# A PSUM bank as the second source of VectorE, and spline sums taken straight from gathered rows

## The chip, the cores and the metric

One core of a Trainium2 chip runs the whole program. The metric is the device time of one execution in microseconds; the kernel before was run three times, and its median is 15019.85 us (15015.09 to 15031.65).

## The reference

A graph with 6250 nodes of 64 features and 200,000 edges, sorted by destination, goes through four layers, each inside `x = layernorm(x + layer(x))`:

```python
# layer 0, edge attention with edge features
e  = leaky_relu(concat(x[src], x[dst], ef) @ W_attn + b);  m = concat(x[src], ef) @ W_ne
ex = exp(e - segment_max(e, dst)[dst]);  z = segment_sum(ex / segment_sum(ex, dst)[dst] * m, dst)
out = relu(concat(x, z) @ W_out)
# layer 1, twice, with an elu between: dot-product attention, 4 heads of 16
ft = x @ W.T;  e = (ft[src] * ft[dst]).sum(-1) / 4;  out = segment_sum(ft[src] * softmax_by_dst(e), dst)
# layer 2, twice, relu behind each: spline convolution, u one number per edge in 0..1
Z0, Z1 = x @ W[0], x @ W[1]
out = segment_sum((1 - u) * Z0[src] + u * Z1[src], dst) / count(dst) + x @ lw + b
# layer 3: h = x @ W.T; rows of src times node_vec[src], summed at the edge's other end, plus own row
```

## The kernel before

The edges are cut into tiles of 128 that have all their destinations in one block of 128 nodes; eight tiles are a chunk (`CH`), sixteen chunks a super-step (`SUPER` = 128 tiles). There are 202 chunks: twelve super-steps of 16 and a last one of 10. The program makes six passes over them: `ef` (layer 0), `dot` twice, `spline` twice, and the scatter of layer 3.

**Gathers.** Each of the first five passes first projects the nodes and writes a table to HBM. GpSimd (POOL) then gathers the row of each edge's source with one indirect DMA a tile (L524), 1616 in a pass, into slots in SBUF: 16 slots of a chunk in `ef` and `dot`, four in `spline`. The rows are 65, 64 and 128 floats wide. SyncE loads the indices of a chunk into `idxb` once the slot's old chunk has been released (`load_idx`): by VectorE's `r_dve` (and ScalarE's `r_act` in `dot`). In the last pass POOL issues 1616 indirect DMAs with addition into HBM (L542).

**Attention passes.** A super-step has a score phase and a message phase. In the score phase VectorE (DVE) builds for each chunk a one-hot of nodes by edges (`one_hot_nodes`, L1094), TensorE (PE) multiplies it (L778, L779 in `ef`, L783 in `dot`), and DVE makes the scores (L1113 and L1115, or L1122 and L1127), which ends in L1168. Then comes the segment maximum by scans (L1176 to L1197), an exponential on ScalarE (L626), and a transposition back to edges by partition: PE transposes `R` into `acc` (L809), ScalarE copies it to `S` (L630). In the message phase DVE builds the one-hot of edges by nodes for each chunk (`one_hot_edges`, L1100: `iotaF` equals `relC`), copies the exponents into `msg` (L1223) and multiplies the rows by them, one instruction a head (L1225). PE adds one-hot times message into `acc`, seven banks of PSUM (`add_chunk`, L742), between zeroing matmuls (L728, L732). DVE adds the banks to `accS` (L1237). `hot` and `msg` have two buffers, which PE gives back by `b_free`.

**Spline passes.** `linear` has the one-hot of L1100 and three more DVE instructions a chunk: `Z0` rows times `invC` = 1 - u (L1254), `Z1` rows times `uC` (L1257), and their sum (L1261). The message's 65th column is a constant one, which counts the edges.

**Scatter.** For each chunk DVE compares the keys of the edges of a tile among themselves (L1335), masks the result with the triangle `tri` (L1341), reduces it (L1344), and makes the index list `idxb` from it (L1345 to L1350), so that each index stands once in a DMA. It waits at L1350 for the DMAs of two chunks before.

Each engine has its own queue in program order; semaphores alone order the engines among each other.

Of the kernel before, what the change touches and what calls it, by code (L numbers as in the profile page):

```python
# [22 lines left out]
P = 128  # L23
BLOCKS = -(-N_NODES // P)
TILES = -(-N_EDGES // P)
CH = 8
# [18 lines left out]
TABLES = 2 * CH  # L45
assert LAST % 2 == 0 and GROUPS * GB == BLOCKS and GB * AC <= BANK
# [27 lines left out]
def gnn(nc, x_in, src_in, dst_in, u_in, eft_in, nv_in, w_ne, w_attn, b_attn, w_out,  # L74
# [7 lines left out]
    with ctx:  # L82
# [12 lines left out]
        tab128 = [dram(f"tab128_{i}", [BLOCKS * P, 2 * D]) for i in range(2)]  # L95
# [34 lines left out]
        S = sb("S", [P, 4, P])  # L130
        R = sb("R", [P, 4, P])
        Fm = sb("Fm", [P, 4, P])
        Mx = sb("Mx", [P, 4, P])
# [20 lines left out]
        prod2 = Mx[:, :, :].rearrange("p a b -> p (a b)")  # L154
# [21 lines left out]
        tri = Fm[:, 0, :]  # L176
# [31 lines left out]
        sm = ctx.enter_context(nc.psum_tensor("sm", [P, BANK], f32))  # L208

# [46 lines left out]
        e_rdy = sem("e_rdy")  # L256
        f_arg = sem("f_arg")
# [29 lines left out]
        TABS = [tab0, tab64[0], tab64[1], tab128[0], tab128[1]]  # L287
        WIDTH = {"ef": 65, "dot": D, "spline": 2 * D}
# [30 lines left out]
        def _(sp):  # L319
# [65 lines left out]
            free = {"r_dve": Tally(SLOTS), "r_act": Tally(SLOTS)}  # L385
            dots = Tally()
            for (kind, heads), table in zip(PASSES, TABS):
# [11 lines left out]
                if kind == "ef":  # L399
                    n_ev.next(GROUPS)  # L400
                relse = {"ef": [("r_dve", r_dve)], "dot": [("r_dve", r_dve), ("r_act", r_act)],
                         "spline": [("r_dve", r_dve)]}[kind]
# [59 lines left out]
                for name, _ in relse:  # L462
                    free[name].next(CHUNKS)
                dots.next({"ef": 2, "dot": 1, "spline": 0}[kind] * CHUNKS)
# [84 lines left out]
        def _(a):  # L549
# [41 lines left out]
            for li, (kind, heads) in enumerate(PASSES):  # L591
                project([xN] if li in (0, 1, 3) else [hN])
                if heads:
# [13 lines left out]
                    def super_step(s, chunks):  # L607
# [20 lines left out]
                        for q in range(pairs):  # L628
                            a.wait_ge(tr_rdy, t_tr.next())
                            A.copy(S[:, q * 2:q * 2 + nb, :].rearrange("p h e -> p (h e)"),  # L630
                                   acc[:, q, 0:nb * P]).then_inc(tr_cp, 1)

                    with loop(a, SUPERS - 1, [(t_tr, 2 * pairs), (t_e, 1), (t_f, 1)]
                              + ([(t_af, 1)] + [(t, CH * 16) for t in rows] if kind == "dot" else
                                 [(t, SCH // 2 * 16) for t in efT] + [(t_rd, SCH)])) as s:
                        super_step(s, SCH)
# [40 lines left out]
        def _(pe):  # L677
# [46 lines left out]
            def open_acc():  # L724
                pe.wait_ge(acc_free, t_acc.next())
                pe.wait_ge(p_ev, n_ev.v + 1)
                for b in range(GROUPS):
                    T.matmul(acc[:, b, :], zeroW[:, :], zeroM[:, :], start=True, stop=False)  # L728

            def close_acc():  # L730
                for b in range(GROUPS):
                    ins = T.matmul(acc[:, b, :], zeroW[:, :], zeroM[:, :], start=False, stop=True)  # L732
                ins.then_inc(acc_rdy, 1)

            def add_chunk(k0, j, rhs, cols, needs_msg):
# [3 lines left out]
                if needs_msg:  # L739
                    pe.wait_ge(msg_rdy, t_msg.next())  # L740
# [4 lines left out]

            for li, (kind, heads) in enumerate(PASSES):
# [6 lines left out]
                if heads:  # L753
# [4 lines left out]
                    cols = D + heads  # L758

                    def super_step(s, chunks):  # L760
# [46 lines left out]
                        for q in range(pairs):  # L807
                            for k in range(nb):
                                ins = T.transpose(acc[:, q, k * P:(k + 1) * P],  # L809
                                                  R[:, q * 2 + k, :], ident[:, :])  # L810
                            ins.then_inc(tr_rdy, 1)

                        pe.wait_ge(f_rhs, t_fr.next())
                        T.matmul(sm[:, 0:heads], hprev[0:heads, :], small4[0:heads, 4:4 + heads],
                                 start=True, stop=True).then_inc(f_all, 1)
                        pe.wait_ge(tr_cp, t_tc.next(2 * pairs))
                        open_acc()
                        with loop(pe, chunks // 2, [(t_hot, 2), (t_msg, 2)]) as h:
                            for j in range(2):
                                add_chunk(s * SUPER + (h * 2 + j) * CH, j,  # L820
                                          lambda r: msg[:, j, r, 0:cols], cols, True).then_inc(b_free, 1)
# [591 lines left out]
```

## Time and profile before

| | |
|---|---|
| median of three runs | 15019.85 us |
| span of the profiled execution | 15013.8 us; its own total time is not listed apart from the three runs |
| PE busy | 8143.6 us, 54% |
| DVE busy | 5527.0 us, 37% |
| ScalarE (ACT) busy | 988.4 us, 7% |
| POOL busy | 11103.7 us, 74% |
| first to last gather: ef | 198.5 to 2378 us |
| first and second dot | 2570.5 to 4798, 4926.7 to 7154 us |
| first and second spline | 7307.6 to 9456, 9543.9 to 11693 us |
| scatter DMAs | 11804.2 to 14886 us |
| granted TensorE clock | 0.512 of full speed on the mean |

The span runs from the first to the last instruction. Busy time is the union of an engine's instructions; it leaves out waits and the sequencer's own work.

### The profile page before, as it was taken

The page shows a single profiled execution, that of the slowest core. Times are in us where ns is not written, and L with a number is a line of the kernel's source. Part 1 is how long each engine was busy: PE and PEld are TensorE (multiplying, and loading weights), DVE is VectorE, ACT ScalarE, POOL GpSimd, SP SyncE. Part 2 cuts the span into 40 slices and gives each one's busy share as a digit, 9 for nine tenths or more (in the row PEclk, how much of TensorE's full clock was granted, in tenths as well). Part 3 has the DMA queues.
Part 4 walks back from the last instruction along what each step waited for, and adds up shares of the span by engine and source line. Part 5 has one row for each costly group of instructions (what it writes and reads, how often), then busy time and mean ns, then how long its engine had stood idle before and what let it go on. Part 6 is the DMA issues. An engine that isn't in the chain of part 4 may idle for free.

```text
span 15013.8 us, 155978 instructions
## 1 busy us (share of the span) xinstructions
PE 8143.6 (54%) x36062; PEld 7485.6 (50%) x36063; DVE 5527.0 (37%) x10201; ACT 988.4 (7%) x2824; POOL 11103.7 (74%) x9743
## 2 busy tenths in 40 slices
PE   3988886666666566666433333433333444444442
PEld 3777776566656556666433333333333444444442
DVE  2333333444445344444422222322222333333333
ACT  1111111000000000000000000000000000000000
POOL 4777773777776677777477777577777588888885
PEclk5555555555555555555555555555555555555555
DMA  4333331122221222222111111111111344444444
GB/s 135 70 70 74 77 77 37 43 50 50 49 48 35 50 47 46 46 46 48 41 50 50 50 50 50 47 50 50 50 50 50 57 68 70 68 69 69 68 70 109
DMA packets 950561, 874.97 MB, mean 58 GB/s; under 512 B 565876, under 2 KB 686786, under 8 KB 946364
## 3 DMA queue, kind: packets, MB, share of 16 engines
q0 software_dynamic: 492512, 427.63, 17.8%
q1 hardware_dynamic: 457947, 446.42, 10.3%
q14 instruction: 92, 0.75, 0.0%
q8 instruction: 10, 0.16, 0.0%
HBM read 778.23 MB, written 95.05 MB: 58 GB/s over the span
## 4 chain that ended last, share of the span: by engine, by line
POOL 68%; issue 21%; PE 4%; DMA 3%; DVE 2%; SPq 0%; POOLq 0%; ACT 0%; DVEq 0%; ACTq 0%
POOL ring L524 39%; POOL sums L542 14%; POOL linN L524 11%; POOL hN L524 3%; DMA sums<-ring,idxb 2%; PE acc L742 2%; PE acc L716 1%; PE acc L709 0%; DMA big<-sums 0%; PE acc L778 0%; PE acc L783 0%; DMA relrow<-rel_d 0%; POOL big L511 0%; DVE hN L1362 0%; PE acc L732 0%
## 5 line engine op out<-in xcount | busy, mean ns | idle before, releaser
L524 POOL DMA_INDIRECT ring<-tab,idxb x5728 | 6195.4, 1082 | 2434.0 <-issue 1744.1
L742 PE MATMUL acc<-msg,hot 128*128 128x65 f32 (+1 forms) x16160 | 3429.9, 408 | 2879.6 <-DVE msg L1261 2840.1
L742 PEld LDWEIGHTS acc<-msg,hot 128*128 128x128 f32 x16160 | 3337.5, 319 | 2995.6 <-issue 2995.4
L542 POOL DMA_INDIRECT sums<-ring,idxb x1616 | 2588.9, 1602 | 603.8 <-issue 439.6
L524 POOL DMA_INDIRECT linN<-tab,idxb x1776 | 1728.0, 973 | 541.3 <-issue 541.3
L783 PE MATMUL acc<-dstN,hot 128*128 x6464 | 1452.0, 423 | 857.0 <-DVE hot L1094 856.1
L783 PEld LDWEIGHTS acc<-dstN,hot 128*128 128x128 f32 x6464 | 1400.8, 331 | 924.3 <-issue 923.6
L849 PE MATMUL acc<-dstN,hot 128*128 x3232 | 741.5, 424 | 1639.9 <-DVE hot L1094 1639.9
L849 PEld LDWEIGHTS acc<-dstN,hot 128*128 128x128 f32 x3232 | 704.7, 331 | 1676.7 <-issue 1676.7
L1100 DVE TENSOR_TENSOR hot<-iotaF,relC 128x1024 f32<-128x1024 f32 x1010 | 1234.1, 1222 | 675.9 <-PE acc L742 651.6
L1254 DVE TENSOR_TENSOR msg<-ring,invC 128x512 f32<-128x512 f32 x404 | 279.7, 692 | 3039.3 <-DMA ring<-tab,idxb 3039.3
L778 PE MATMUL acc<-rhsE,efs 64*128 64x65 f32 x3232 | 1104.5, 442 | 185.8 <-DVE S L1115 70.1
L1094 DVE TENSOR_SCALAR hot<-relrow,iotaP 128x1024 f32<-128x1024 bf16 (+1 forms) x808 | 564.1, 702 | 1208.3 <-DMA relrow<-rel_d 1154.4
L778 PEld LDWEIGHTS acc<-rhsE,efs 64*128 64x128 f32 x3232 | 800.5, 306 | 221.0 <-issue 124.5
L1350 DVE CAST idxb<-Fm 128x8 int32<-128x8 f32 x202 | 38.2, 189 | 1950.8 <-DMA sums<-ring,idxb 1950.8
L860 PE MATMUL acc<-ring,big 128*128 128x64 f32 x3232 | 731.3, 421 | 0.0
L860 PEld LDWEIGHTS acc<-ring,big 128*128 128x128 f32 x3232 | 713.6, 333 | 0.0
L524 POOL DMA_INDIRECT hN<-tab,idxb x576 | 546.5, 949 | 175.5 <-issue 175.5
L1225 DVE TENSOR_TENSOR msg<-big,S 128x128 f32 (+1 forms) x1818 | 497.3, 328 | 0.0
L604 ACT COPY efs<-efs 64x128 f32 (+1 forms) x1616 | 341.3, 292 | 1601.1 <-DVEq L1117 1446.2
L1122 DVE SCALAR_TENSOR_TENSOR Fm<-acc,linN 128x512 f32<-128x512 f32 x148 | 102.1, 690 | 619.0 <-DMA linN<-tab,idxb 588.4
L779 PE MATMUL acc<-dstN,hot 128*128 x1616 | 303.4, 188 | 0.0
(234 smaller groups left out, 5046.4 us busy)
## 6 DMA issues: line engine op xcount, KB each, us to landing
relrow<-rel_d SPq DMA_DIRECT2D x808, 256.0 KB
ring<-keyR_d SPq DMA_DIRECT2D x202, 512.0 KB, 4.7
ring<-tab,idxb POOLq DMA_INDIRECT x5728, 2.5
efs<-eft_dram SPq DMA_DIRECT2D x202, 256.0 KB
linN<-tab,idxb POOLq DMA_INDIRECT x1776
sums<-ring,idxb POOLq DMA_INDIRECT x1616, 3.2
sums<-linN SPq DMA_DIRECT2D x16, 1568.0 KB, 17.5
big<-sums SPq DMA_DIRECT2D x16, 1568.0 KB, 7.0
```

Of the source, the lines that this page charges most:

```text
L524: pool.indirect_dma_start(slot(kind, j)[:, r, :], None, table, bass.IndirectOffsetOnAxis(ap=idxb[:, j, r:r + 1], axis=0)).then_inc(g_row[j ...
L542: pool.indirect_dma_start(sums_d[j * CH + r], bass.IndirectOffsetOnAxis(ap=idxb[:, j, r:r + 1], axis=0), sums_out[:, j, r * D:(r + 1) * D] ...
L604: ins = A.copy(ef[:, j % 2, r, :], efRF[:, j % 2, ds(at[r], P)])
L742: ins = T.matmul(accF[:, ds(at[r], cols)], hot[:, j % 2, r * P:(r + 1) * P], rhs(r), start=False, stop=False)
L778: T.matmul(d[:, 0:65], ef[:, j, st, :], rhsE[:, :], start=True, stop=True)
L779: ins = T.matmul(d[:, 65:68], hotB[:, j, st * P:(st + 1) * P], dstB[:, ds(o * 2, 3)], start=True, stop=True)
L783: ins = T.matmul(d, hot[:, j % 2, st * P:(st + 1) * P], dstN[:, ds(o, D)], start=True, stop=True)
L849: ins = T.matmul(acc[:, j, r * D:(r + 1) * D], hot[:, j, r * P:(r + 1) * P], dstN[:, ds(o, D)], start=True, stop=True)
L860: ins = T.matmul(acc[:, 2 + j, r * D:(r + 1) * D], same[:, j, r * P:(r + 1) * P], h_edge[:, j, r * D:(r + 1) * D], start=True, stop=True)
L1094: V.tensor_scalar(to[:, j % 2, :], relrow[:, j % 2, :], iotaP[:, 0:1], None, ALU.is_equal).then_inc(hot_rdy, 1)
L1100: V.tensor_tensor(hot[:, j % 2, :].rearrange("p (s n) -> p s n", n=P), iotaF[:, :].unsqueeze(1).to_broadcast([P, CH, P]), relC[:, ds(k0, C ...
L1225: ins = V.tensor_tensor(msg[:, j, :, q * w:(q + 1) * w], b[:, :, q * w:(q + 1) * w], ex[:, :, q:q + 1].to_broadcast([P, CH, w]), ALU.mult)
```

## The change

PSUM's eighth bank, `sm`, gets standing contents. A copy of the iota (`iotaS`) lies there from the start and is L1100's source in place of `iotaF`. In the attention passes PE transposes the exponents into it (`exP`), half a super-step of tiles at a time (`exponents(0)`, `exponents(1)`), with the new semaphore `x_rdy`; DVE reads them there, and ScalarE's copy L630 goes. All heads are multiplied in one instruction. In the scatter the chunk's keys are copied there (`keyP`) and the triangle `tri` lies there.

The spline tables hold 129 floats a row: `Z0`, a one, and `Z1 - Z0` (a subtraction on the weights, once). The message goes: since (1-u) Z0 + u Z1 = Z0 + u (Z1 - Z0), PE multiplies the gathered rows themselves, first 65 columns by the one-hot, then 64 columns by `uhot`, the one-hot times u, which DVE builds with eight `tensor_scalar` instructions a chunk. The slot is released by `b_free`, after PE. The zeroing matmuls write 476 columns of a bank for 512.

```diff
+ZW = 2 * D + 1
+USED = GB * AC
+HCH = SCH // 2
...
+        quads = sb("quads", [P, 4, 4, P])
+        S, R, Fm, Mx = (quads[:, i, :, :] for i in range(4))
+        uhot = quads[:, :, :, :].rearrange("p (j a) b c -> p j (a b c)", j=2)
...
+        HALF = SUPER // 2
+        exP = sm[:, 0:4 * HALF]
+        iotaS = sm[:, 2 * P:3 * P]
+        facP = sm[:, 3 * P:3 * P + 4]
+        tri = sm[:, 0:P]
+        keyP = sm[:, P:P + 2 * CH].rearrange("p (j s) -> p j s", j=2)
...
-                         "spline": [("r_dve", r_dve)]}[kind]
+                         "spline": [("b_free", b_free)]}[kind]
...
-                        for q in range(pairs):
-                            a.wait_ge(tr_rdy, t_tr.next())
-                            A.copy(S[:, q * 2:q * 2 + nb, :].rearrange("p h e -> p (h e)"),
-                                   acc[:, q, 0:nb * P]).then_inc(tr_cp, 1)
...
-                    T.matmul(acc[:, b, :], zeroW[:, :], zeroM[:, :], start=True, stop=False)
+                    T.matmul(acc[:, b, 0:USED], zeroW[:, :], zeroM[:, 0:USED], start=True, stop=False)
...
+            def add_rows(k0, j):
+                at = offsets(k0)
+                z = slot("spline", j)
+                pe.wait_ge(hot_rdy, t_hot.next())
+                pe.wait_ge(g_row[j], rows[j].next(CH * 16))
+                for r in range(CH):
+                    T.matmul(accF[:, ds(at[r], D + 1)], hot[:, j % 2, r * P:(r + 1) * P], z[:, r, 0:D + 1],
+                             start=False, stop=False)
+                pe.wait_ge(msg_rdy, t_msg.next())
+                for r in range(CH):
+                    ins = T.matmul(accF[:, ds(at[r], D)], uhot[:, j % 2, r * P:(r + 1) * P], z[:, r, D + 1:ZW],
+                                   start=False, stop=False)
+                ins.then_inc(b_free, 1)
...
+                    def exponents(half):
+                        hold(pe)
+                        at = slice(half * HALF, (half + 1) * HALF)
+                        for q in range(heads):
+                            ins = T.transpose(exP[:, q * HALF:(q + 1) * HALF], R[at, q, :], ident[at, at])
+                        ins.then_inc(x_rdy, 1)
...
+                        for half, n in ((0, HCH), (1, chunks - HCH)):
+                            if half:
+                                exponents(1)
+                            with loop(pe, n // 2, [(t_hot, 2), (t_msg, 2)]) as h:
...
+            link(V.tensor_copy(iotaS, iotaF[:, :]))
...
+            link(V.tensor_tensor(rhs2[:, :, D:2 * D], rhs2[:, :, D:2 * D], rhs2[:, :, 0:D], ALU.subtract))
...
-                        V.tensor_copy(st.rearrange("p (a b w) -> p a b w", b=2, w=2 * D), o4[:, :, :, 0:2 * D])
+                        V.tensor_copy(s4[:, :, :, 0:D], o4[:, :, :, 0:D])
+                        V.tensor_copy(s4[:, :, :, D + 1:ZW], o4[:, :, :, D:2 * D])
...
-                                iotaF[:, :].unsqueeze(1).to_broadcast([P, CH, P]),
+                                iotaS.unsqueeze(1).to_broadcast([P, CH, P]),
                                 relC[:, ds(k0, CH)].unsqueeze(2).to_broadcast([P, CH, P]),
...
+                    for half, n in ((0, HCH), (1, chunks - HCH)):
+                        if half:
+                            v.wait_ge(x_rdy, t_x.next())
+                            hold(v)
...
-                            for q in hd:
-                                ins = V.tensor_tensor(msg[:, j, :, q * w:(q + 1) * w], b[:, :, q * w:(q + 1) * w],
-                                                      ex[:, :, q:q + 1].to_broadcast([P, CH, w]), ALU.mult)
+                                V.tensor_tensor(msg[:, j, :, 0:D].rearrange("p s (h w) -> p s h w", w=w),
+                                                b[:, :, 0:D].rearrange("p s (h w) -> p s h w", w=w),
+                                                ex.unsqueeze(3).to_broadcast([P, CH, heads, w]),
+                                                ALU.mult).then_inc(msg_rdy, 1)
...
-                    V.tensor_tensor(m, z[:, :, 0:D], invC[:, ds(k, CH)].unsqueeze(2).to_broadcast([P, CH, D]),
-                                    ALU.mult)
...
-                    V.tensor_tensor(m, m, pv, ALU.add).then_inc(msg_rdy, 1)
+                    for r in range(CH):
+                        ins = V.tensor_scalar(uhot[:, j, r * P:(r + 1) * P], iotaS, relC[:, ds(k + r, 1)],
+                                              uC[:, ds(k + r, 1)], ALU.is_equal, ALU.mult)
+                    ins.then_inc(msg_rdy, 1)
...
+                ones_z = big[:, 0:BLOCKS * ZW].rearrange("p (b w) -> p b w", w=ZW)[:, :, D:D + 1]
+                link(V.memset(ones_z, 1.0))
...
+                    link(V.tensor_copy(keyP[:, j, :], key))
...
-                                    key.unsqueeze(2).to_broadcast([P, CH, P]), ALU.is_equal).then_inc(same_rdy, 1)
+                                    keyP[:, j, :].unsqueeze(2).to_broadcast([P, CH, P]),
+                                    ALU.is_equal).then_inc(same_rdy, 1)
```

## Rows read from the trace of the kernel before

**Rows 1.** The page: span; busy time, share and instructions by engine.
```profile
span 15013.8 us, 155978 instructions
...
PE 8143.6 (54%) x36062; PEld 7485.6 (50%) x36063; DVE 5527.0 (37%) x10201; ACT 988.4 (7%) x2824; POOL 11103.7 (74%) x9743
```

**Rows 2.** The page: the chain that ended last, shares of the span by engine.
```profile
POOL 68%; issue 21%; PE 4%; DMA 3%; DVE 2%; SPq 0%; POOLq 0%; ACT 0%; DVEq 0%; ACTq 0%
```

**Rows 3.** L524: ns min/median/max, idle, who waited; group of L542.
```profile
L524 POOL DMA_INDIRECT ring<-tab,idxb x5728: 938/944/2641, 198.5 to 11692.2; - x198
...
  issue: 2461.0, 8075
...
  DVE Fm L1122: 1091.2, 147
...
L542 POOL DMA_INDIRECT sums<-ring,idxb x1616 | 2588.9, 1602 | 603.8 <-issue 439.6 <-ACT ring L666 112.3 <-DVE idxb L1350 51.9
```

**Rows 4.** L524 by stretch: length, POOL busy (x count), clock, DMA, GB/s.
```profile
198.00:2453.00 2255.00, 1687.08 (x1616) 0.52 0.34 72
2560.00:4865.00 2305.00, 1735.14 (x1616) 0.52 0.21 47
...
7303.00:9470.00 2167.00, 1656.08 (x1616) 0.50 0.20 49
...
sum 14316.00, POOL 8469.88; mean POOL 1411.65
...
3447.00:3525.00 78.00, 62.31 (x52) 0.57 0.12 22
3525.00:3624.00 99.00, 75.53 (x78) 0.50 0.29 69
```

**Rows 5.** Timeline of a spline chunk: start us, us, engine, line, operation.
```profile
8001.60 1.22 DVE L1100 TENSOR_TENSOR hot<-iotaF,relC 128x1024 f32<-128x1024 f32 x1
...
8001.81 3.67 PE L742 MATMUL acc<-msg,hot 128*128 128x65 f32 x16 [6.99 <-DVE msg L1261]
8002.07 1.56 POOL L524 DMA_INDIRECT ring<-tab,idxb  x1 [0.30 <-issue]
```

**Rows 6.** Timeline of the end of an ef message phase.
```profile
1296.93 3.62 DVE L1237 TENSOR_TENSOR accS<-accS,acc 128x3332 f32<-128x3332 f32 x1 [7.54 <-PE acc L732]
...
1299.59 0.94 POOL L524 DMA_INDIRECT ring<-tab,idxb  x1 [0.30 <-issue]
```

**Rows 7.** Timeline of a scatter chunk, DVE and POOL.
```profile
13345.85 1.54 POOL L542 DMA_INDIRECT sums<-ring,idxb  x1 [0.31 <-issue]
13347.16 0.20 DVE L1350 CAST idxb<-Fm 128x8 int32<-128x8 f32 x1 [8.96 <-DMA sums<-ring,idxb]
13347.34 0.75 DVE L1094 TENSOR_SCALAR hot<-relrow,iotaP 128x1024 f32<-128x1024 bf16 x1
13347.70 1.80 POOL L542 DMA_INDIRECT sums<-ring,idxb  x1 [0.30 <-DVE idxb L1350]
13348.01 1.22 DVE L1335 TENSOR_TENSOR big<-ring,invC 128x1024 f32<-128x1024 f32 x1
...
13349.38 1.23 DVE L1341 TENSOR_TENSOR big<-big,Fm 128x1024 f32<-128x1024 f32 x1 [0.15 <-DVE big L1335]
...
13349.81 2.21 POOL L542 DMA_INDIRECT sums<-ring,idxb  x1 [0.30 <-issue]
```

**Rows 8.** Groups by line: count, busy us, mean ns, idle before.
```profile
L1225 DVE TENSOR_TENSOR msg<-big,S 128x128 f32 (+1 forms) x1818 | 497.3, 328 | 0.0
...
L1206 DVE TENSOR_SCALAR msg<-iotaF,small 4x128 f32<-4x128 f32 (+1 forms) x39 | 12.3, 315 | 1.4
```

**Rows 9.** Timeline of an ef score phase: ends of chunks 0, 10, 15.
```profile
1308.34 0.16 DVE L1115 TENSOR_REDUCE S<-acc 128x4 f32<-128x12 f32 x1
...
1367.01 0.16 DVE L1115 TENSOR_REDUCE S<-acc 128x4 f32<-128x12 f32 x1
...
1402.21 0.16 DVE L1115 TENSOR_REDUCE S<-acc 128x4 f32<-128x12 f32 x1
```

## What I expect, before the run

> **What bounds the kernel now.** I read the page first. GpSimd (POOL) is busy 74% of the span and every other engine less [rows 1], and the chain that ended last is 68% POOL and 21% "issue" [rows 2]. The issue time is not free time of another engine: 2461.0 us of it lie in 8075 gaps between gathers [rows 3], so 0.305 us belongs to each. The kernel is six streams of 1616 indirect DMAs, one after the other (ef, dot, dot, spline, spline, scatter), and what counts is what one DMA costs.
>
> That cost has a floor and a surplus. The shortest gather is 938 ns and the median 944 [rows 3]; with the gap that is 1.249 us, or 9.99 us for a chunk of eight and 159.9 us for a super-step of 128. By pass: ef 1687.08 us busy, dot 1735.14, spline 1656.08, each for 1616, and 8469.88 for all five [rows 4]. Floors of 1616 x 0.944 = 1525.5 leave a surplus of 162, 210 and 131, and 842 over all five. The scatter's mean is 1602 ns [rows 3] against 1.54 us for an undisturbed one [rows 7]: 1616 x 0.06 = 97 us.
>
> The timeline says where the surplus comes from. In a spline chunk a gather issued at 8002.07, while VectorE (DVE) builds the one-hot at L1100 from 8001.60 for 1.22 us, takes 1.56 us [rows 5]. It seems to need something 0.1 us after its start, gets it when the DVE instruction ends (8002.82) and then needs 0.82 us more. In the scatter the same happens behind L1341 (2.21 against 1.54) and, smaller, behind L1094 (1.80) [rows 7]. But L1237, a 3.62 us DVE instruction with one input in SBUF and one in PSUM, stretches nothing: a gather issued under it takes 0.94 [rows 6]. L1100 and L1341 have both inputs in SBUF. So I take the holder to be a DVE instruction with two SBUF tensor inputs, and also L1094, whose one input streams faster than one element a cycle.
>
> The Trainium skill agrees ("SBUF — State Buffer", practical consequences under its port table): a DVE instruction with two SBUF inputs contends with a GpSimd one that reads SBUF, one with a single SBUF input outside the two-port modes does not; rows 5 and 6 are the two sides of that. The same bullets report a probe in which a tensor_tensor did not stall a DMA; by that alone the stretches would have another cause and the time would stay near 15,020 (rival 4 below).
>
> **The change, part by part.**
>
> *Spline passes.* Per chunk three DVE instructions go (L1254, L1257, L1261), L1100's iota comes from PSUM, and eight tensor_scalars of 128 elements come. None has two SBUF tensors left. The whole surplus, 131 us a pass, goes: **-262**. Costs that hide: the eight new ones are nearest to L1225 (128 elements; 328 ns with a longer form mixed in) and L1206 (315 ns, with a per-partition scalar) [rows 8], say 0.3, so 2.4 us, and DVE has 3.6 us of work in a chunk of 9.99. It would have to be over 1.0 us each to matter. PE goes from 16 matmul records in 3.67 us [rows 5] to 32 in about 7.3, also under 9.99; its cover is 2.6 us. The gathered rows now stay in their slot until PE has read them. With four slots the index load for chunk n waits for chunk n-4: PE is done with that about one chunk's time after its last gather (landing plus 7.3), two chunks' time before the slot is wanted. At the end of a pass the second set of matmuls is bare: +3.7, less the DVE arithmetic that went; I take **+2 a pass**, +4, with the extra copies in evac_spline inside it. The added subtraction, the copies of the iota and the memset of ones are single instructions between passes: under 1 us together.
>
> *Dot passes.* Windows of one super-step show 52 gathers with 62.31 us busy in the message phase (surplus 13.2) and 78 with 75.53 in the score phase (surplus 1.9, L1094's kind) [rows 4]. Over the pass the surplus is 210/12.6 = 16.6 a super-step; 13.2/15.1 of it, 14.5, is the message phase's. L1100 and the four L1225 cause it, and both become one-SBUF-input instructions. Is POOL still the bound? DVE waited 1091 us for gathers in the two dot passes (L1122 [rows 3]), 42 a super-step, so 14.5 is well covered. The eleven full super-steps after the first give 11 x 14.4 = 158. A cost: the exponents come in halves, and the second half is transposed by PE only after its last matmul of the first, and DVE's next one-hot waits for it. PE then waits for four transposes (about 0.9 with latency), the one-hot of 1.22 [rows 5], and the copy and the product of 512 elements, at L1100's pace of 1.2 ns an element 0.6 and 0.2 more. That is a bubble of 3 to 3.5 us a super-step, hidden under POOL except in the last two, where no gathers are left to hide it: +6. **-152 a pass, -304**. Two ACT copies go too, but DVE waited there for the factor of the carry anyway: nothing. The smaller zeroing matmuls (476 columns for 512) give 0.2 us a super-step: nothing.
>
> *Ef pass.* Here POOL is only just the bound. In one super-step chunk 0 is scored at 1308.50 and chunk 10 at 1367.17: 5.87 a chunk, with DVE waiting for PE [rows 9]. At that pace chunk 15 would be scored at 1308.50 + 15 x 5.87 = 1396.5; the trace has 1402.37, because its gathers came late. So of the 162/12.6 = 12.8 us a super-step that POOL gains, PE lets 5.9 through, and the bubble is no longer hidden: with one transpose instead of four I put it at 3.0, loop turns included. Gain 11 x 2.9 = 32, less two bare bubbles: **-26**. If the bubble cost nothing it would be -65, at 4 us of bubble -13.
>
> *Scatter.* L1335 and L1341 get one PSUM input; the added copy of the key is hidden (DVE waits 8.96 us there [rows 7]). The 2.21 goes back to 1.54, the 1.80 stays (L1094). The pair comes once in two chunks: 101 x 0.67 = **-68**; the other 101 x 0.26 = 26 stays. The mean surplus of 97 bounds it above; if L1094 now meets both chunks, -42.
>
> Sum: -262 + 4 - 304 - 26 - 68 = -656. The profiled span is 15013.8 [rows 1]; its own total time is not given apart, and the median of the three runs is 6 us over the span. 15013.8 - 656 = 14357.8, plus 6: **14,364 us**.
>
> By the Trainium skill ("VectorE: DVE Perf Modes", the table of the errata section) a DVE instruction from PSUM has a fixed part 62 cycles, some 65 ns, longer than from SBUF. That would lengthen the bubble by 0.2 us and give an estimate of 14,367; no row here shows one form from both memories.
>
> **The unknown cost.** No row shows a tensor_scalar from PSUM whose two per-partition scalars lie in SBUF. Below, it holds nothing: L1206 reads its scalar from SBUF too and lies outside every stretch that I read, but runs on 1 or 4 partitions. Above, a scalar counts as a second SBUF input: then 2.4 us of every chunk hold, in pieces of 0.3. POOL would get in between pieces, as it did between L1094 and L1335 [rows 7]: L1335 has two SBUF inputs and runs to 13349.23, yet the 1.80 of the scatter issued at 13347.70 is explained by L1094's end alone (13348.09, plus 1.4). Two or three gathers a chunk would lose 0.15 us: 0.3-0.4 x 202 x 2 = +120 to +160. I take the low end, since the holding rows all have two streamed tensors.
>
> **Rivals.**
> 1. *Forecast*, 76%: the two-input hold goes, ef turns to a PE bound. 14,364, own range 14,300 to 14,420.
> 2. *The scalars hold too*, 12%: 14,364 + 140 = about 14,500.
> 3. *The spline passes gain nothing*, 5%: PE's chunk exceeds 10.6 us, or slots come free late. For it: doubled PE work at a granted clock that now gives 3.67 us a set. Against: 7.3. It needs 3.3 us of overhead a chunk. 14,364 + 262 = 14,626.
> 4. *The change doesn't do what it says*, 3%: broadcasts from PSUM hold as before. Stretches stay, three bubbles show: about 15,020. Against it: L1237, though that has no broadcast. The probe in "SBUF — State Buffer" of the Trainium skill would lead here too.
> 5. *Slower*, 4%: the table row grows from 512 to 516 bytes. If such a row makes POOL write two descriptors and a gather goes from 0.94 toward the scatter's 1.54, 3232 gathers cost up to +1939: 16,300. It decides from 656/3232 = 0.20 us a gather. Against it: rows of 256, 260 and 512 bytes share the floor of 938 to 944 ns, so length has not counted so far.
>
> The numbers: cases 1 to 3 are faster, 93%; case 4 is within 0.2% (30 us, about what this kernel's measurement can tell), 3%; case 5 slower, 4%. The range runs from 14,290 to 14,500: case 1 whole, with a freer ef pass below, and the nearer half of case 2.
>
> **What would show it.** Gathers' mean near 0.944 in the spline passes, with L1100 still 1.22 and nothing at 1.5; a spline pass of about 2,020 us from first to last gather; dot super-steps of some 163 us; ef super-steps of 170 with POOL waiting for its indices; PE busy near 0.7 in the spline slices; scatter mean 1.56. A gather median over 1.0 in spline points to case 2 or 5, PE without gaps there to case 3, stretches under L1100 to case 4. Most able to prove me wrong: the size of the ef pass's bubble and what L1094 does once its phase against the gathers has moved.

## The result, and the profile after

The changed kernel takes 14400.47 us (median of four runs, 14397.7 to 14403.39), the kernel before, run beside it, 15025.75: a ratio of 0.9586 (95% interval 0.9572 to 0.96), 4.1% less. The forecast was 14,364, the range 14,290 to 14,500. The profiled span is 14395.8 us against 15013.8.

The page of the changed kernel: span, busy time by engine, and the chain that ended last by engine.

```profile
span 14395.8 us, 171565 instructions
...
PE 9577.6 (67%) x42643; PEld 8939.0 (62%) x42644; DVE 5771.2 (40%) x11242; ACT 962.0 (7%) x2759; POOL 10275.4 (71%) x9743
...
POOL 57%; issue 19%; PE 16%; DVE 3%; DMA 3%; SPq 0%; POOLq 0%; ACT 0%; DVEq 0%; ACTq 0%
```

Against [rows 1, 2]: POOL's busy time is down by 828.3 us, its share of the chain from 68% to 57%, and PE has come into the chain with 16%. PE is busier by 1434 us, with the second product of the spline passes.

The most telling view is one that cuts the span at the first DMA of each pass. Columns: stretch, its length, POOL's busy time and count of instructions, granted TensorE clock, DMA share, GB/s. First the kernel before, then the changed one; the order is ef, dot, dot, spline, spline, scatter.

```profile
198.50:2570.50 2372.00, 1687.08 (x1617) 0.52 0.32 69
2570.50:4926.70 2356.20, 1735.15 (x1617) 0.52 0.21 46
4926.70:7307.60 2380.90, 1734.59 (x1617) 0.52 0.21 46
7307.60:9543.90 2236.30, 1656.06 (x1616) 0.50 0.20 49
9543.90:11804.20 2260.30, 1656.98 (x1616) 0.50 0.19 49
11804.20:15013.80 3209.60, 2588.93 (x1616) 0.50 0.46 74
```

```profile
198.40:2581.80 2383.40, 1536.32 (x1616) 0.51 0.32 68
2581.80:4788.90 2207.10, 1562.29 (x1616) 0.52 0.22 49
4788.90:7020.40 2231.50, 1563.35 (x1617) 0.52 0.22 49
7020.40:9127.90 2107.50, 1524.75 (x1616) 0.50 0.24 53
9127.90:11256.90 2129.00, 1524.79 (x1616) 0.50 0.24 52
11256.90:14395.80 3138.90, 2519.11 (x1616) 0.50 0.47 75
```

Differences of the lengths: ef **+11.4**, dot -149.1 and -149.4, spline -128.8 and -131.3, scatter -70.7, sum -617.9. In spline and scatter a pass gains what POOL's busy time loses, within 4 us. In dot it gains 149 of 173 us: the matmuls of eleven super-steps come 14.3 us sooner each (162.96 us for 177.25 in the first dot pass), and the rest of the pass, where no gather is left to wait for, is 8 us longer. In ef it is 150.8 us less of busy gathers, and 11.4 us more of time.

Gathers by table (shortest, median, longest ns; stretch), then three groups by line (count, busy us and mean ns, idle before):

```profile
L533 POOL DMA_INDIRECT ring<-tabS,idxb x3232: 939/944/962, 7020.4 to 11144.0; - x191
L533 POOL DMA_INDIRECT ring<-tab,idxb x2496: 939/944/1346, 198.4 to 6823.1; - x192
```

```profile
L551 POOL DMA_INDIRECT sums<-ring,idxb x1616 | 2519.1, 1559 | 604.9 <-issue 440.2 <-ACT ring L671 112.9 <-DVE idxb L1384 51.8
...
L1136 DVE TENSOR_TENSOR hot<-sm,relC 128x1024 f32<-128x1024 f32 x1010 | 1236.3, 1224 | 3428.9 <-PE acc L761 2502.4 <-PE acc L746 679.2 <-PE sm L786 224.0
...
L1293 DVE TENSOR_SCALAR quads<-sm,relC,uC 128x128 f32<-128x128 f32 x3232 | 1063.0, 401 | 0.0
```

The median of 944 is that of [rows 3]; in the spline passes (`tabS`, rows of 516 bytes) the longest is now 962, where it was 1609 in these passes before (the 2641 of [rows 3] lies in a dot pass). L551 is the scatter's DMA, 1559 ns for 1602. L1136 is the one-hot that was L1100: 1224 ns, as before. L1293 is the one-hot times u, 401 ns each.

The timeline of a spline chunk, as [rows 5]:

```profile
8000.59 3.67 PE L757 MATMUL acc<-ring,hot 128*128 128x65 f32 x16 [3.07 <-DMA ring<-tabS,idxb]
...
8004.06 3.62 PE L761 MATMUL acc<-ring,quads 128*128 128x64 f32 x16
...
8007.81 0.94 POOL L533 DMA_INDIRECT ring<-tabS,idxb  x1 [0.30 <-issue]
8007.83 1.23 DVE L1136 TENSOR_TENSOR hot<-sm,relC 128x1024 f32<-128x1024 f32 x1 [6.39 <-PE acc L761]
...
8008.97 2.63 DVE L1293 TENSOR_SCALAR quads<-sm,relC,uC 128x128 f32<-128x128 f32 x8
8009.06 0.94 POOL L533 DMA_INDIRECT ring<-tabS,idxb  x1 [0.30 <-issue]
```

Both gathers take 0.94, the second under the eight L1293. But the first was issued 0.02 us ahead of L1136, and such a gather isn't stretched in e3 either, where the operand is back in SBUF; so this pair alone doesn't show that the hold is gone. Elsewhere in the spline passes a gather is issued behind the start of the one-hot:

```profile
7038.93 1.23 DVE L1136 TENSOR_TENSOR hot<-sm,relC 128x1024 f32<-128x1024 f32 x1 [14.38 <-PE acc L761]
...
7039.13 0.94 POOL L533 DMA_INDIRECT ring<-tabS,idxb  x1 [0.30 <-issue]
```

There are 131 gathers issued between 0.05 us behind the start of L1136 and 0.15 us ahead of its end, and all of them take 940 to 947 ns. In the kernel before 402 gathers were issued so under L1100; all took 1498 to 1609 ns and ended 0.81 to 0.83 us behind the end of L1100. PE's two sets take 3.67 and 3.62 us, and it waits for gathers between chunks: spline stays bound by POOL.

The scatter, as [rows 7]:

```profile
12765.25 0.76 DVE L1130 TENSOR_SCALAR hot<-relrow,iotaP 128x1024 f32<-128x1024 bf16 x1
12765.62 1.79 POOL L551 DMA_INDIRECT sums<-ring,idxb  x1 [0.30 <-DVE idxb L1384]
...
12766.20 1.22 DVE L1368 TENSOR_TENSOR big<-ring,sm 128x1024 f32<-128x1024 f32 x1
12767.58 1.22 DVE L1375 TENSOR_TENSOR big<-big,sm 128x1024 f32<-128x1024 f32 x1 [0.16 <-DVE big L1368]
...
12767.72 1.54 POOL L551 DMA_INDIRECT sums<-ring,idxb  x1 [0.31 <-issue]
```

The DMA under L1375 takes 1.54 (2.21 before); the one under L1130, the tensor_scalar that was L1094, still takes 1.79.

Now the pass that missed. The timeline between the halves of an ef message phase:

```profile
1096.16 2.34 PE L746 MATMUL acc<-msg,hot 128*128 128x65 f32 x10
...
1098.43 0.36 PE L786 MATMUL sm<-ident,quads 64*128 64x64 f32 x1
1099.40 1.22 DVE L1136 TENSOR_TENSOR hot<-sm,relC 128x1024 f32<-128x1024 f32 x1 [5.59 <-PE sm L786]
...
1100.61 0.68 DVE L1266 TENSOR_TENSOR msg<-big,sm 128x512 f32 x1
...
1101.42 1.97 PE L746 MATMUL acc<-msg,hot 128*128 128x65 f32 x8 [2.63 <-DVE msg L1266]
```

PE ends the first half at 1098.50 (1096.16 + 2.34; the row before has the transpose at 1098.43), and multiplies again at 1101.42: 2.9 us, where in the kernel before the matmuls ran on without a gap. The size is the 3.0 of the prediction. What was not in the prediction stands in the clock. First the kernel before, at the start of a first half and over the rest of it; then the changed kernel: the same super-step, in the same pieces, and in the last row the whole first half two super-steps later. Columns: stretch, length, PE busy and count, granted clock, DMA share, GB/s.

```profile
1068.50:1072.00 3.50, 3.50 (x27) 0.84 0.10 19
1072.00:1075.50 3.50, 2.64 (x24) 1.00 0.50 97
1075.50:1079.00 3.50, 3.28 (x19) 0.63 0.17 28
1079.00:1092.80 13.80, 13.80 (x67) 0.50 0.12 19
```

```profile
1070.90:1074.40 3.50, 3.50 (x17) 0.50 0.26 63
1074.40:1077.90 3.50, 3.50 (x18) 0.50 0.35 72
1077.90:1098.50 20.60, 20.60 (x98) 0.50 0.16 26
1420.10:1444.20 24.10, 23.11 (x130) 0.64 0.22 38
```

Before, the zeroing matmuls still ran at 0.50; about 1 us into the half PE was granted the full 2.4 GHz (1.00) for some 7 us, and the half was over after 24.2 us. In the changed kernel the same half shows the granted 0.50, which is 1.2 GHz, from its first matmul on, and lasts 27.6; two super-steps later the full clock is granted again and the half lasts 24.1. Of the twelve full super-steps of ef, 8 had the short half before (22.9 to 24.7 us) and 2 have it after.

POOL, which bound this pass before, now waits in it for index loads, since VectorE, which itself waits for PE to free `hot` and `msg`, gives the slots back late. The gathers of the ef pass, idle time by what ended it (us, times):

```profile
  issue: 487.0, 1598
  DMA idxb<-idx_d: 195.0, 18
```

126.1 us of the second row is the wait ahead of the first gather, which the kernel before has as well. The other 17 waits, 69 us, are new: 64 of it are five of 10.4 to 14.6 us, one a super-step from 1495 us on.

### The profile page after: what moved, and what is told of

It is laid out like the page before. It is cut to its first block, busy times and chain, and to the rows that moved or that the text cites. A ratio compares the mean times of both kernels' runs of the same rounds, so it can differ in the third digit from the quotient of the medians.

```text
span 14395.8 us, 171565 instructions
## 1 busy us (share of the span) xinstructions
PE 9577.6 (67%) x42643; PEld 8939.0 (62%) x42644; DVE 5771.2 (40%) x11242; ACT 962.0 (7%) x2759; POOL 10275.4 (71%) x9743
## 4 chain that ended last, share of the span: by engine, by line
POOL 57%; issue 19%; PE 16%; DVE 3%; DMA 3%; SPq 0%; POOLq 0%; ACT 0%; DVEq 0%; ACTq 0%
POOL ring L533 31%; POOL sums L551 15%; POOL linN L533 8%; PE acc L807 6%; PE acc L746 6%; POOL hN L533 3%; DMA sums<-ring,idxb 2%; PE acc L808 1%; PE acc L721 1%; DMA relrow<-rel_d 1%; PE acc L714 0%; DVE accS L1279 0%; DMA big<-sums 0%; PE acc L737 0%; PE acc L733 0%
## 5 line engine op out<-in xcount | busy, mean ns | idle before, releaser
L533 POOL DMA_INDIRECT ring<-tabS,idxb x3232 | 3049.5, 944 | 1250.9 <-issue 984.4
L533 POOL DMA_INDIRECT ring<-tab,idxb x2496 | 2373.2, 951 | 1393.4 <-issue 754.9
L551 POOL DMA_INDIRECT sums<-ring,idxb x1616 | 2519.1, 1559 | 604.9 <-issue 440.2
L1136 DVE TENSOR_TENSOR hot<-sm,relC 128x1024 f32<-128x1024 f32 x1010 | 1236.3, 1224 | 3428.9 <-PE acc L761 2502.4
L757 PE MATMUL acc<-ring,hot 128*128 128x65 f32 x6464 | 1482.9, 421 | 1203.4 <-DMA ring<-tabS,idxb 1203.4
L757 PEld LDWEIGHTS acc<-ring,hot 128*128 128x128 f32 x6464 | 1408.8, 330 | 1278.7 <-issue 1278.7
L746 PEld LDWEIGHTS acc<-msg,hot 128*128 128x128 f32 x9696 | 1994.9, 321 | 167.0 <-issue 166.7
L746 PE MATMUL acc<-msg,hot 128*128 128x68 f32 (+1 forms) x9696 | 2015.5, 408 | 121.7 <-DVE msg L1266 111.8
L761 PE MATMUL acc<-ring,quads 128*128 128x64 f32 x6464 | 1461.2, 421 | 0.0
L761 PEld LDWEIGHTS acc<-ring,quads 128*128 128x128 f32 x6464 | 1427.3, 333 | 0.0
L1130 DVE TENSOR_SCALAR hot<-relrow,iotaP 128x1024 f32<-128x1024 bf16 (+1 forms) x808 | 566.3, 705 | 1323.2 <-DMA relrow<-rel_d 1259.1
L1293 DVE TENSOR_SCALAR quads<-sm,relC,uC 128x128 f32<-128x128 f32 x3232 | 1063.0, 401 | 0.0
```

The costliest lines, as they stand in the source:

```text
L533: pool.indirect_dma_start(slot(kind, j)[:, r, :], None, table, bass.IndirectOffsetOnAxis(ap=idxb[:, j, r:r + 1], axis=0)).then_inc(g_row[j ...
L551: pool.indirect_dma_start(sums_d[j * CH + r], bass.IndirectOffsetOnAxis(ap=idxb[:, j, r:r + 1], axis=0), sums_out[:, j, r * D:(r + 1) * D] ...
L746: ins = T.matmul(accF[:, ds(at[r], cols)], hot[:, j % 2, r * P:(r + 1) * P], rhs(r), start=False, stop=False)
L757: T.matmul(accF[:, ds(at[r], D + 1)], hot[:, j % 2, r * P:(r + 1) * P], z[:, r, 0:D + 1], start=False, stop=False)
L761: ins = T.matmul(accF[:, ds(at[r], D)], uhot[:, j % 2, r * P:(r + 1) * P], z[:, r, D + 1:ZW], start=False, stop=False)
L1130: V.tensor_scalar(to[:, j % 2, :], relrow[:, j % 2, :], iotaP[:, 0:1], None, ALU.is_equal).then_inc(hot_rdy, 1)
```

## The experiments

Two questions stood open: what the hold is and which edits earn the gain (A: two streamed SBUF inputs of one DVE instruction, rivals: the message that is left out, PE's place, the form of the product), and why the ef pass gave nothing. e4, e8 and e10 start from the kernel before, the others from the changed one. Lengths of the passes, by the view above, in us:

| | ef | dot | dot | spline | spline | scatter |
|---|---|---|---|---|---|---|
| before | 2372.0 | 2356.2 | 2380.9 | 2236.3 | 2260.3 | 3209.6 |
| changed | 2383.4 | 2207.1 | 2231.5 | 2107.5 | 2129.0 | 3138.9 |
| e1 | 2332.2 | 2209.3 | 2231.9 | 2107.5 | 2129.0 | 3136.7 |
| e2 | 2381.8 | 2203.1 | 2229.7 | 2107.4 | 2129.1 | 3138.0 |
| e3 | 2387.5 | 2330.6 | 2350.5 | 2162.6 | 2232.6 | 3139.0 |
| e4 | 2331.0 | 2200.8 | 2228.6 | 2111.4 | 2134.8 | 3207.5 |
| e5 | 2386.5 | 2209.2 | 2235.0 | 2111.6 | 2136.1 | 3141.7 |
| e6 | 2401.4 | 2179.8 | 2207.8 | 2108.1 | 2129.7 | 3113.9 |
| e7 | 2373.0 | 2178.2 | 2208.1 | 2108.8 | 2130.4 | 3113.9 |
| e8 | 2371.3 | 2169.1 | 2199.8 | 2117.8 | 2142.8 | 3113.4 |
| e9 | 2340.0 | 2179.0 | 2205.2 | 2108.1 | 2129.2 | 3116.0 |
| e10 | 2333.9 | 2168.9 | 2198.5 | 2111.0 | 2134.0 | 3115.5 |

**e3, the operand put back.** The changed kernel, with L1136 alone reading its iota from SBUF:

```diff
-                                iotaS.unsqueeze(1).to_broadcast([P, CH, P]),
+                                iotaF[:, :].unsqueeze(1).to_broadcast([P, CH, P]),
```

> The changed kernel, with the one-hot of edges reading its iota from SBUF again; everything else as changed. Theory A (a DVE instruction with two SBUF tensors holds a gather until it ends): gathers of 1.4 to 2.2 us come back under the one-hot, 0.5 to 0.6 us a chunk, 100 to 125 us in each spline and dot pass, ef little (PE is its bound), total +400 to +500, about 14,850. Rival B (the gain came from the fewer and other DVE instructions): under +100.

Measured: 14804.14 us, ratio to the kernel before 0.9862 (0.9847 to 0.9877). Dot loses 123.5 and 119.0 us again, spline 55.1 and 103.6 (100 to 125 was expected of each), ef only 4.1, though its gathers are busy for 134.6 us more: there PE sets the pace. A timeline of this kernel shows the held gather:

```profile
8025.19 1.23 DVE L1136 TENSOR_TENSOR hot<-iotaF,relC 128x1024 f32<-128x1024 f32 x1 [5.99 <-PE acc L761]
8025.38 1.85 POOL L533 DMA_INDIRECT ring<-tabS,idxb  x1 [0.30 <-issue]
```

Issued 0.19 us behind the start of the instruction, it ends 0.81 us behind the instruction's end (8027.23 against 8026.42), the 0.82 of [rows 5]. With no message and no other two-input instruction in the chunk, this one operand holds the gathers. What decides is who starts first. All 153 gathers of the spline passes that were issued from 0.05 us behind the start of L1136 on (and 0.15 us or more ahead of its end) end 0.81 to 0.82 us behind its end. None that was issued up to 0.1 us ahead of it is stretched (953 ns at most), and one at 8005.41, 0.01 us behind an L1136 at 8005.40, takes 0.94, while that L1136 takes 1.27 us itself. The spline passes lose less than dot, as their chunks mostly fall in the second way: 57 and 105 gathers over 1 us in the two passes, of 202 chunks each.

**e4, the operand moved alone.** The kernel before, with only the iota copied to PSUM and read there:

```diff
+        iotaS = sm[:, 2 * P:3 * P]
...
+            link(V.tensor_copy(iotaS, iotaF[:, :]))
...
-                                iotaF[:, :].unsqueeze(1).to_broadcast([P, CH, P]),
+                                iotaS.unsqueeze(1).to_broadcast([P, CH, P]),
```

> The kernel before with one part of the change alone: the one-hot of edges reads the iota from PSUM. Theory A: a spline pass falls by about 120 us (the three message instructions hold almost nothing, as they start just behind a gather's early access), a dot pass by 120 to 140 (the four products still hold briefly), ef by 30 to 60 (no half-way bubble), the scatter 0: total about 14,450. Rival B (the message instructions and the products carry a good part of the surplus): less than 350 us gained, over 14,670.

Measured: 14418.06 us, ratio 0.9608 (0.9593 to 0.9622). A spline chunk of it, to be held against [rows 5]:

```profile
8004.45 1.22 DVE L1102 TENSOR_TENSOR hot<-sm,relC 128x1024 f32<-128x1024 f32 x1
...
8004.97 0.94 POOL L525 DMA_INDIRECT ring<-tab,idxb  x1 [0.30 <-issue]
```

The gather is issued 0.52 us into the one-hot and takes 0.94, where the one of [rows 5], issued 0.47 us into it, took 1.56. So it is with all 402 gathers that the one-hot meets in the spline passes: 940 to 954 ns, where the 402 before took 1498 to 1609.

One operand's place gives 600 us, where the whole change gave 617.9: ef -41, dot -155.4 and -152.3, spline -124.9 and -125.5, scatter -2.1. In the four dot and spline passes together that is 558.1 us, against the changed kernel's 558.6; e4 is 52 us better in ef and 69 worse in the scatter. Its spline passes keep L1254, L1257 and L1261 and lie 3.9 and 5.8 us above the changed kernel: that is all that the second product and the message left out are worth.

**e5, the form with two scalars.** The changed kernel, with L1293 reading its iota from SBUF:

```diff
-                        ins = V.tensor_scalar(uhot[:, j, r * P:(r + 1) * P], iotaS, relC[:, ds(k + r, 1)],
+                        ins = V.tensor_scalar(uhot[:, j, r * P:(r + 1) * P], iotaF[:, :], relC[:, ds(k + r, 1)],
```

> The changed kernel, with the eight tensor_scalars of a spline chunk reading the iota from SBUF; their two per-partition scalars lie in SBUF as before, the one-hot keeps its PSUM source. Theory A (what holds is the second read stream of a tensor: two SBUF tensors, or one SBUF tensor read at more than one element a cycle): the eight get shorter than 401 ns and hold gathers as L1130 does, in pieces, 0.1 to 0.4 us a chunk, +20 to +80 us a spline pass. Rival B (with per-partition scalars this form does not stream two elements a cycle): duration the same 330 to 400 ns, gathers stay at 944 ns, total within 10 us of the changed kernel's.

Measured: 14417.04 us, ratio 0.9584 (0.9569 to 0.9599), where the changed kernel has 0.9586. The spline passes are 4.1 and 7.1 us longer. A group of this kernel, and a piece of its timeline:

```profile
L533 POOL DMA_INDIRECT ring<-tabS,idxb x3232 | 3059.2, 947 | 1256.7 <-issue 984.2 <-DMA idxb<-idx_d 272.5
```

```profile
7030.94 2.14 DVE L1293 TENSOR_SCALAR quads<-iotaF,relC,uC 128x128 f32<-128x128 f32 x8
7031.31 1.05 POOL L533 DMA_INDIRECT ring<-tabS,idxb  x1 [0.30 <-issue]
```

The gathers' mean goes from 944 to 947, so the cost is near rival B's. But the trace shows theory A's hold, in small. All 563 gathers issued 0.15 us or more into one of these instructions end at least 0.81 us behind its end, where 0.69 us occurs in the changed kernel; 248 gathers take more than 962 ns, the longest 1055, and in the changed kernel none does. The other way round, 376 of the 3232 instructions take more than 410 ns, up to 558. With the tensor in PSUM and the same two scalars in SBUF (the changed kernel) nothing is stretched, so it is the SBUF tensor that holds and not the scalars. The hold costs little, since each instruction lasts only 342 ns (median; 401 from PSUM).

**e1, the bubble taken away.** The changed kernel, with all 128 exponents of an ef super-step transposed at once (one head needs only 128 columns):

```diff
-                        at = slice(half * HALF, (half + 1) * HALF)
-                        for q in range(heads):
+                        at = slice(0, P) if heads == 1 else slice(half * HALF, (half + 1) * HALF)
+                        if heads == 1:
+                            ins = T.transpose(exP[:, 0:P], R[:, 0, :], ident[:, :])
+                        for q in range(heads if heads > 1 else 0):
...
-                        for half, n in ((0, HCH), (1, chunks - HCH)):
+                        for half, n in (((0, chunks),) if heads == 1 else ((0, HCH), (1, chunks - HCH))):
```

> The changed kernel, but in the ef pass (one head) all 128 exponents are transposed at once, so the message phase has no half-way stop; dot and spline as changed. Theory A (the ef pass gained nothing because the engines' cycle, PE first, is its bound and the half-way bubble of 3.1 us a super-step ate what PE would have let through): the ef cycle falls from 174.3 to about 171 us, the pass by 35 to 42, span about 14,358. Theory B (ef is held by something that came with the PSUM reads, not by the bubble): under 15 us.

Measured: 14351.71 us, ratio 0.9565 (0.9552 to 0.9578). The ef pass is 51.2 us shorter: 13 bubbles of 3.1 (the gap of 2.93, for matmuls that overlap by 0.20) make 41; short first halves in 5 super-steps for 2, some 3 us each, the rest. The bubble's size and its place on the path are shown. Against the kernel before, ef gains 39.8 us here, where the prediction had 65 for a bubble that costs nothing.

**e2, the zeroing matmuls.** Does the shorter burst cost the clock its grant? The changed kernel with 512 columns again:

```diff
-USED = GB * AC
+USED = 512
```

> The changed kernel with the zeroing matmuls at 512 columns again. Theory A (the shorter zeroing burst is why the 1.0 clock is granted less often behind it, so that the first half of the message phase takes 27.6 us in more super-steps where before it took 24 to 25): the grants come back, ef falls by 10 to 25 us in spite of 0.4 us more a super-step. Rival B (which super-steps get the grant depends on when the phase falls, not on the burst): ef the same to +5 us, total the same to +6.

Measured: 14390.09 us, ratio 0.9588 (0.9575 to 0.9601), ef -1.6 us, and again 10 of 12 first halves long. Giving the columns back did not give the grants back.

**e6, the last form that holds.** L1130 is a tensor_scalar with one SBUF tensor, and the rows behind it still showed 1.79 in the scatter. Here it is a tensor_tensor whose second input is a column of iota in PSUM:

```diff
+        iotaC = sm[:, 3 * P + 8:3 * P + 9]
...
-                V.tensor_scalar(to[:, j % 2, :], relrow[:, j % 2, :], iotaP[:, 0:1], None,
+                V.tensor_tensor(to[:, j % 2, :], relrow[:, j % 2, :], iotaC.to_broadcast([P, CH * P]),
                                 ALU.is_equal).then_inc(hot_rdy, 1)
```

> The changed kernel, with the one-hot of nodes (the tensor_scalar L1130, the last holder) written as a tensor_tensor against a column of PSUM: slower itself (about 1.22 us in place of 0.75 or 0.49) but with one SBUF stream. Theory A: stretches under it vanish; a dot pass loses its 37 us of surplus, the scatter its 27, ef stays (PE bound): total -80 to -105, about 14,305. Rival B (DVE's longer instruction delays PE in the score phase and eats it): ef +20 or more, total gain under 50.

Measured: 14348.36 us, ratio 0.9543 (0.9528 to 0.9557). Dot gains 27.3 and 23.7, the scatter 25.0, whose mean falls from 1559 to 1543 ns; ef loses 18.0. The total, about 52 us, falls short of theory A's 80 to 105 by what ef loses and by a third of the dot gain. L1130 does hold, though it has one SBUF tensor, as the prediction had assumed of it; and in a pass bound by PE the slower form costs time.

**e7, both.** e1 and e6 together, no further edit.

> The changed kernel with both edits: ef's exponents transposed at once, and the one-hot of nodes against a PSUM column. Theory A: the two gains add, 14,352 - 95 = about 14,257. Rival B (ef's PE cycle now waits for the longer DVE instruction): 14,280 or more.

Measured: 14309.87 us, ratio 0.9513 (0.95 to 0.9526). The gains do not add, as rival B had it: ef is 40.8 us above e1's. Why stands in the groups, in this kernel by shape (the one-hot is float in dot and scatter, bf16 in ef):

```profile
L1134 DVE TENSOR_TENSOR hot<-relrow,sm 128x1024 f32<-128x1024 bf16 x606 | 737.7, 1221 | 557.2 <-DMA relrow<-rel_d 510.8 <-issue 31.7 <-DVE accS L1283 14.5
...
L1134 DVE TENSOR_TENSOR hot<-relrow,sm 128x1024 bf16<-128x1024 bf16 x202 | 245.7, 1221 | 721.3 <-DMA relrow<-rel_d 714.3 <-DVE accS L1283 7.0
```

**e8, the operands alone.** The kernel before, with all operand places changed (iota, node column, `tri`, keys) and nothing else: the message stays, and so does ScalarE's copy of the exponents. The edits are those of e4 and e6, and in the scatter

```diff
+                    link(V.tensor_copy(keyP[:, j, :], key))
...
-                                    key.unsqueeze(2).to_broadcast([P, CH, P]), ALU.is_equal).then_inc(same_rdy, 1)
+                                    keyP[:, j, :].unsqueeze(2).to_broadcast([P, CH, P]),
+                                    ALU.is_equal).then_inc(same_rdy, 1)
```

> The kernel before with operand places changed and nothing else: iota, the node column, the triangle and the keys read from PSUM; message arithmetic, four products a chunk, ScalarE's copy and 128-wide tables all as before. Theory A (the whole gain is the hold, and taking the message out of the spline passes gave nothing of its own): 14,418 - 69 for the scatter's L1341 - 95 = about 14,255, level with e7_both to 20 us. Rival B (the halved DVE work and the one product matter once everything else holds nothing): 14,290 or more.

Measured: 14310.14 us, ratio 0.9517 (0.9504 to 0.953), level with e7. The spline passes are 9.0 and 12.4 us longer than in e7, the dot passes 9.1 and 8.3 shorter, which fits their having no stop between the halves. The absolute time expected was missed by 55, 40 of them in ef, as in e7. By its number alone the run is rival B's (14,290 or more), but e7, which has the one product and no message in the spline passes, lies as high.

**e9 and e10, the form chosen by pass.** e7 and e8, with the one-hot of nodes a tensor_scalar in ef alone:

```diff
+                if to is hotB:
+                    V.tensor_scalar(to[:, j % 2, :], relrow[:, j % 2, :], iotaP[:, 0:1], None,
+                                    ALU.is_equal).then_inc(hot_rdy, 1)
+                else:
                     V.tensor_tensor(to[:, j % 2, :], relrow[:, j % 2, :], iotaC.to_broadcast([P, CH * P]),
```

> The kernel of e7 (the changed kernel, all 128 exponents of an ef super-step transposed at once, the one-hot of nodes compared as a tensor_tensor against a PSUM column), but in the ef pass alone the one-hot of nodes is a tensor_scalar again. Theory A: what e7 lost against the sum of its two parts was the longer one-hot in the ef pass, 1221 ns where the tensor_scalar took 705, on a pass that TensorE bounds; ef comes back to 2332 us, as in e1, and the other five passes stay as in e7, so 14310 - 41 = 14270 us (14255 to 14285). Theory B: the ef pass stays near 2370 us for another reason that came with e7, and the time stays at 14300 to 14320.

> The kernel of e8 (the kernel before, with the places of the operands changed alone), with the one-hot of nodes a tensor_scalar again in the ef pass. Theory A: ef returns to what it was in e4, 2331 us (2371 in e8), the rest stays as in e8: 14310 - 40 = 14270 us (14255 to 14285), level with e9 within 15 us, so that the message that is left out and the second product have no share in the time. Theory B: they have one that ef hid: then this run stays 20 us or more above e9.

Measured: e9 14271.02 us, ratio 0.9509 (0.9496 to 0.9522); e10 14262.6 us, 0.9506 (0.9493 to 0.9519). Both beat the changed kernel by about 120 us by the ratios (129 and 138 by the medians, taken at another time), and e10 does so with no edit to the algorithm. The 8 us between the two are within their intervals. Groups of e9:

```profile
L1138 DVE TENSOR_TENSOR hot<-relrow,sm 128x1024 f32<-128x1024 bf16 x606 | 737.6, 1220 | 540.2 <-DMA relrow<-rel_d 494.6 <-issue 30.9 <-DVE accS L1287 14.5
...
L1135 DVE TENSOR_SCALAR hot<-relrow,iotaP 128x1024 bf16<-128x1024 bf16 x202 | 103.1, 515 | 697.7 <-DMA relrow<-rel_d 690.6 <-DVE accS L1287 7.1
```

In bf16 from and to SBUF the tensor_scalar takes 515 ns, where the tensor_tensor took 1221 (the 705 of the expectation is a mean over the bf16 and the float form). ef gets back 33.0 us of 40.8 in e9 and 37.4 in e10; the 7.8 that are missing to e1 go with long first halves, 10 of 12 against 7.

## Why the prediction came out as it did

The pass lengths give each term: spline -260.1 for -258 (the -262 and the +4 together), dot -149.1 and -149.4 for -152 each, scatter -70.7 for -68, ef +11.4 for -26. The sum is -617.9 for -656, and 37.4 of the 38 us of error are the ef term's.

- *The hold.* Right, and shown by e3 and e4: the place of one operand makes 600 of 618 us. The bullet of the Trainium skill that was weighed against it ("SBUF — State Buffer", the practical consequences) has a DVE tensor_tensor and a DMA side by side without a stall. These indirect DMAs, which POOL issues itself, were stretched where they met the one-hot, by 0.55 to 0.67 us in the spline passes of the kernel before and by up to 1.05 in e3, and not in e4 or in the changed kernel; here the measurement decides, and rival 4 is out.
- *L1094 holds too.* Right: 1.79 is left behind it after the change, and e6 takes the surplus away in dot and scatter (1543 ns a DMA in the scatter, its floor).
- *The spline passes.* Stretches gone, PE's two sets at 3.67 and 3.62 (7.3 predicted), POOL still the bound. The price of a uhot instruction was mis-sized, 0.3 for 0.401, at no cost, since DVE waits 6.39 us a chunk. Rivals 2 (scalars hold) and 5 (516 bytes) are excluded by the longest of 962 ns among 3232, rival 3 (PE as the bound) by PE's wait of 1203 us for these gathers. The price of rival 2, 120 to 160 us for a hold in pieces of 0.3 us, was far too high: e5 has such a hold, from the SBUF tensor, and it costs 11 us in both passes.
- *The dot passes.* The super-step has 163.0 us on the mean of eleven in the first dot pass (predicted 163), the bubble 3.25 us of gap. The term is 3 us too large a pass.
- *The scatter.* 1.54 under L1375, 1.79 behind L1130: mean 1559 (predicted 1.56).
- ***The ef pass: the step that failed*** is "of the 12.8 us a super-step that POOL gains, PE lets 5.9 through". The bubble was right, 3.1 for 3.0, and e1 shows that it lies bare. The 5.9 came from [rows 9], one super-step whose message phase had the short first half of a granted clock. By the same reading (ends of chunks 0 to 15, against 88.1 us at PE's pace) the lateness of chunk 15 is 4.7 us on the mean of the eleven, not 5.9, since behind a long half PE comes later and POOL less late. That is 13 us of the pass. Most of the rest is PE's own time. The changed kernel's super-steps take 171.3 and 171.8 us behind the two short halves, 173.9 to 174.6 behind the long ones, so with PE as the bound a long half costs its full 2.8 us. Before, with POOL as the bound, super-steps with a long half took 174.5 us on the mean and the others 172.8, so it cost 1.7, and there were three among the eleven; now there are nine. That is 20 us more. A lateness of 0.2 us a super-step that stayed and the bubble's 3.1 make some 3. Eleven super-steps come to +6.7 us in place of -32, and the rest of the pass to +5 for +6. With all halves short it would have been about -14, an estimate from the two short ones.

What stays open is why the full clock was granted behind the zeroing matmuls in 8 of 12 super-steps of ef before and in 2 after. The other kernels here have 0 to 7: e5 0, e2 2, e9 2, e3, e8 and e10 4, e1 and e4 5, e7 6, e6 7. The column count does not sort them (e2, with 512 columns, has 2; e1, with 476, has 5), and no run tells whether it is PE's idle stretches ahead of the zeroing or their phase. That no single run's count decides can be seen in pairs whose ef passes run the same instructions: e1 and e9 have 5 and 2, the changed kernel and e5 2 and 0.

## What to carry to other kernels

Where GpSimd issues gathers back to back, look at what VectorE does while one is stretched: a tensor_tensor with both inputs in SBUF that has started before it holds it to the end of the instruction, a tensor_scalar on one SBUF tensor too, and a standing operand copied once into a spare PSUM bank takes the hold away, with no other edit. Then ask for each pass which engine is the bound: in one that PE bounds, the same repair gave 41 us at best, and a half-way stop of 3 us, a slower form of the one-hot or a clock not granted took it back. A wait or a lateness that is the difference of two engines should be taken over all super-steps, not from one.

## What the hardware showed besides

- The same compare took 1224 ns (median) with both inputs in SBUF (L1100 before) and with one in PSUM (e4): PSUM as the second source cost nothing at 1024 elements. At 128 elements, with two per-partition scalars, it cost 59 ns (median 401 in the changed kernel against 342 in e5).
- An indirect gather costs 944 ns plus 0.305 between two, with rows of 256, 260, 512 and 516 bytes alike.
- The hold works both ways, weakly on this side: L1136 took 1.27 us where it started together with a gather (e3), 1.22 to 1.23 otherwise, and L1293 up to 558 ns for 342 (e5).
